# Re-laying the order of work inside an attention group

### What is the reference?

```python
x = x + _L0_xattn_ref(_layernorm(x), ctx_1024, ...)    # two attentions and a feed-forward
x = x + _L0_ffn_ref(_layernorm(x), ...)                # 4 layers of 4 experts
x = x + _L1_xattn_ref(ctx_1024, ctx_1024, _layernorm(x), ...)
x = x + _L1_ffn_ref(_layernorm(x), ...)                # 8 experts and a shared one
...
# _L0_xattn_ref
sa = _mha(input, input, Wq1, bq1, Wk1, bk1, Wv1, bv1, causal=True)
out1 = _layernorm(sa @ Wo1 + bo1 + input, ln1_g, ln1_b)
ca = _mha(out1, encoder_out, Wq2, bq2, Wk2, bk2, Wv2, bv2, causal=False)
out1 = _layernorm(out1 + ca @ Wo2 + bo2, ln2_g, ln2_b)
ff = jax.nn.relu(out1 @ W_ff1 + b_ff1) @ W_ff2 + b_ff2
out = _layernorm(ff + out1, ln3_g, ln3_b)
...
# _mha
scores = jnp.einsum('bhqd,bhkd->bhqk', q, k) / jnp.sqrt(H_DIM)
attn = jax.nn.softmax(scores, axis=-1)
o = jnp.einsum('bhqk,bhkd->bhqd', attn, v)
```

### Which lines change?

Each group's side work is laid out anew over its eight units. The next group's input turn, query projection and key projection stand in units 0, 1 and 2; the output of the group before is turned in unit 2 and projected in unit 3; the feed-forward stands in units 4 to 7, its last product behind unit 7; the value projection stays in unit 5. The copies QH are made one head at a time, in units 1, 3, 4 and 5, and QL one head at a time, in units 2, 4, 6 and 7. VectorE's and GpSimd's steps of the output and the feed-forward move behind the pieces they need, in part into the next group; what the last groups then lack is done behind the loop. The waits for the shared bank follow the new order. No step of the computation is added or left out. The diff, cut to the order of work:

```diff
         LEAD = 4 if ff else 2
-        HEADS_AT = {5: (0, 1, 2), 6: (3,)} if ff else {4: (0,), 5: (1, 2), 6: (3,)}
+        HEADS_AT = {1: 0, 3: 1, 4: 2, 5: 3}
+        LOWS_AT = {2: 0, 4: 1, 6: 2, 7: 3}
...
-                    if u == 1 and not first:
-                        if feed:
-                            transpose_out(g - 1, 1 - par, s.yt_ready, g - 1)
-                        elif cross and not last:
-                            transpose_out(g - 1, 1 - par, s.ct_ready, C0 + g + 2)
+                    if u == 2 and not first:
+                        if not last:
+                            transpose_out(g - 1, 1 - par, s.q_ready, G0 + g + 2)
+                        elif ff:
+                            transpose_out(g - 1, 1 - par, s.f_read, g - 2)
                         else:
                             transpose_out(g - 1, 1 - par, s.v_ready, G0 + g + 1)
-                    if u == 2 and not first:
-                        project_out(g - 1)
-                    if u == 3 and not last:
-                        transpose_x(g + 1, 1 - par)
-                    if u == 4 and ff and not last:
-                        project_q(g + 1, 1 - par)
+                    if u == 4 and feed:
+                        ff_turn(g - 2, par, s.z_read, G0 + g)
+                    if u == 5 and feed:
+                        ff_up(g - 2, 0, s.yt_ready, g - 1)
+                    if u == 6 and feed:
+                        if last:
+                            ff_up(g - 2, 1, s.relu, 2 * g - 3)
+                        else:
+                            ff_up(g - 2, 1, s.v_ready, G0 + g + 2)
 
                     less_maximum(g, u)
                     if u % 2 == 0 and (u or not first):
                         turn_output(*sequence_before(g, u))
 
-                    if u == 0 and feed:
-                        if last:
-                            ff_turn(g - 2, par, s.v_ready, G0 + g + 1)
+                    if u == 0 and not last:
+                        transpose_x(g + 1, 1 - par)
+                    if u == 1 and not last:
+                        project_q(g + 1, 1 - par)
+                    if u == 2 and not last:
+                        if first:
+                            project_k(g + 1, 1 - par, s.q_ready, G0 + g + 2)
                         else:
-                            ff_turn(g - 2, par, s.ct_ready, C0 + g + 2)
-                    if u == 1 and feed:
-                        ff_up(g - 2, 0, s.ot_ready, G0 + g)
-                    if u == 2 and feed:
-                        ff_up(g - 2, 1, s.z_read, G0 + g)
-                    if u == 3 and feed:
-                        if not last:
-                            pe.wait_ge(s.xt_ready, G0 + g + 2)
+                            project_k(g + 1, 1 - par, s.ot_ready, G0 + g)
+                    if u == 3 and not first:
+                        project_out(g - 1, not last)
+                    if u == 5 and not last:
+                        if feed:
+                            project_v(g + 1, 1 - par, s.relu, 2 * g - 3)
+                        elif first:
+                            project_v(g + 1, 1 - par, s.k_read, G0 + g + 2)
+                        else:
+                            project_v(g + 1, 1 - par, s.z_read, G0 + g)
+                    if u == 7 and feed:
                         ff_down(g - 2)
-                    if u == 3 and not ff and not last:
-                        project_q(g + 1, 1 - par)
-                    if u == 4 and not last:
-                        project_k(g + 1, 1 - par)
-                    if u == 5 and not last:
-                        project_v(g + 1, 1 - par)
...
-                    if u == 1 and not first:
+                    if u == 2 and not first:
                         ot_copy(g - 1)
-                    if u == 3 and not last:
+                    if u == 4 and feed:
+                        yt_copy(g - 2)
+                    if u in (5, 6) and feed:
+                        relu(g - 2, u - 5)
+                    exps(g, u)
+                    if u == 0 and not last:
                         xt_copy(g + 1, 1 - par)
-                    if u == 4 and ff and not last:
+                    if u == 1 and not last:
                         q_bias(g + 1, 1 - par)
-                    exps(g, u)
-                    if u == 0 and feed:
-                        yt_copy(g - 2)
-                    if u in (1, 2) and feed:
-                        relu(g - 2, u - 1)
-                    if u == 3 and not ff and not last:
-                        q_bias(g + 1, 1 - par)
-                    if u == 4 and not last:
+                    if u == 2 and not last:
                         k_bias(g + 1, 1 - par)
                     if u in HEADS_AT and not last:
-                        q_heads(g + 1, 1 - par, HEADS_AT[u])
+                        q_heads(g + 1, 1 - par, (HEADS_AT[u],))
...
-                    if u == 2 and not first:
-                        read_output(g - 1)
                     if u % 2 == 0 and (u or not first):
                         gb, b = sequence_before(g, u)
                         normalise(gb, par if u else 1 - par, b)
                         ln_stats(dve, s.li, input_source(g + 2), tin)
                     if u == 1 and ahead:
                         short_aggregate(dve, s.li, LI0 + g + 2, tin)
-                    if u == 4 and ahead:
+                    if u == 3 and ahead:
                         apply_input(g + 2, par)
-                    if norm_out and not first:
-                        if u == 2:
-                            output_stats(g - 1)
-                        if u == 3:
-                            short_aggregate(dve, s.lo, G0 + g - 1, tout)
-                        if u == 5:
-                            apply_output(g - 1)
-                    if u == 1 and ff and some(g - 2):
+                    if u == 1 and norm_out and some(g - 1):
+                        apply_output(g - 2)
+                    if u == 0 and fed:
+                        ff_residual(g - 3, 1 - par)
+                    if u == 3 and fed:
+                        short_aggregate(dve, s.lf, g - 3, tff)
+                    if u == 5 and fed:
                         ff_apply(g - 3)
-                    if feed:
-                        if u == 3:
-                            ff_read(g - 2)
-                        if u == 4:
-                            ff_residual(g - 2, par)
-                        if u == 6:
-                            short_aggregate(dve, s.lf, g - 2, tff)
+                    if u == 5 and norm_out and not first:
+                        output_stats(g - 1)
+                    if u == 6 and norm_out and not first:
+                        short_aggregate(dve, s.lo, G0 + g - 1, tout)
+                    if u in LOWS_AT and not last:
+                        q_low(g + 1, 1 - par, (LOWS_AT[u],))
+                    if u == 3 and not first:
+                        read_output(g - 1)
                     if u == 5 and not last:
                         values(g + 1, 1 - par)
-                    if u in (6, 7) and not last:
-                        q_low(g + 1, 1 - par, (2 * u - 12, 2 * u - 11))
+                    if u == 7 and feed:
+                        ff_read(g - 2)
...
             over_groups(dve, NG, body, LEAD)
+            if norm_out:
+                apply_output(NG - 2)
             normalise(NG - 1, 1, GB - 1)
+            if ff:
+                ff_residual(NG - 3, (NG - 3) % 2)
             read_output(NG - 1)
             if norm_out:
                 output_stats(NG - 1)
                 short_aggregate(dve, s.lo, G0 + NG - 1, tout)
+                if ff:
+                    short_aggregate(dve, s.lf, NG - 3, tff)
                 apply_output(NG - 1)
...
-                if ph == 1 and after_next(g):
+                if norm_out and some(g - 1):
+                    output(g - 2, par)
+                spread(g, par, 2)
+                if ff and some(g - 2):
+                    short_root(pool, s.lf, g - 3, tff, K.eps, K.power)
+                if not last:
+                    k_difference(g + 1, 1 - par)
+                if after_next(g) and ph < 2:
                     source(g + 2, par)
-                spread(g, par, 2)
+                spread(g, par, 3)
+                if not norm_out and not first:
+                    output(g - 1, 1 - par)
+                if ff and some(g - 2):
+                    ff_output(g - 3)
+                if not last:
+                    spread(g + 1, 1 - par, 0)
                 if norm_out and not first:
                     short_root(pool, s.lo, G0 + g - 1, tout, K.eps, K.power)
-                if not norm_out and not first:
-                    output(g - 1, 1 - par)
-                spread(g, par, 3)
-                if ph == 0 and after_next(g):
-                    source(g + 2, par)
-                if not last:
-                    k_difference(g + 1, 1 - par)
```

(81 more changed lines are left out.)

### What did one profiled run look like?

How to read it: one execution, slowest core, us unless ns; L and a number is a source line. 1 busy time by engine, 2 the same in 40 slices (tenths; PEclk the granted TensorE clock), 3 DMA queues, 4 the chain that set the end, 5 groups by cost and what they waited for, 6 DMA issues and landing times. The chain is left out here.

```text
span 1898.7 us, 42605 instructions
## 1 busy us (share of the span) xinstructions
PE 1694.0 (89%) x16282; PEld 1387.9 (73%) x16282; DVE 1050.5 (55%) x3448; ACT 829.9 (44%) x1250; POOL 658.5 (35%) x823
## 2 busy tenths in 40 slices
PE   4998889888865999999999999999999798896778
PEld 3666656655544898899999999999999665664666
DVE  3776745566665665545334544444343356655775
ACT  2554535445421434443444444444444355553443
POOL 2333332234433443446344364333544212121000
PEclk9999978899875999999999999999999789897899
DMA  4000000000002000010000100000000000000000
GB/s 151 3 2 3 2 12 7 12 7 2 2 1 78 1 1 1 0 51 1 1 0 1 51 1 1 0 2 1 1 0 1 23 7 13 6 1 2 6 18 22
DMA packets 18711, 23.58 MB, mean 12 GB/s; under 512 B 1648, under 2 KB 15472, under 8 KB 17520
## 3 DMA queue, kind: packets, MB, share of 16 engines
q1 hardware_dynamic: 18544, 21.28, 3.4%
HBM read 19.18 MB, written 2.10 MB: 11 GB/s over the span
## 5 line engine op out<-in xcount | busy, mean ns | idle before, releaser
L1211 ACT ACTIVATE moe_HT<-ps,moe_B 128x512 f32<-128x512 f32 x512 | 340.7, 691 | 372.4 <-PE ps L1128 371.7
L1141 PEld LDWEIGHTS ps<-moe_W,moe_HT 128*128 128x128 f32 x4096 | 477.6, 192 | 15.5 <-DVE moe_ACC L1306 5.7
L1141 PE MATMUL ps<-moe_W,moe_HT 128*128 128x128 f32 x4096 | 478.7, 275 | 4.0 <-DVE moe_ACC L1306 4.0
L1306 DVE SCALAR_TENSOR_TENSOR moe_ACC<-ps,moe_G,moe_ACC 128x128 f32<-128x128 f32 x384 | 107.9, 343 | 332.7 <-POOL moe_ACC L1387 200.7
L1126 PE MATMUL ps<-moe_XH,moe_WH 128*128 128x512 f32 x512 | 215.6, 421 | 0.0
L1127 PE MATMUL ps<-moe_XH,moe_WL 128*128 128x512 f32 x512 | 203.7, 398 | 0.0
L1128 PE MATMUL ps<-moe_XL,moe_WH 128*128 128x512 f32 x512 | 203.2, 397 | 0.0
L708 DVE TENSOR_REDUCE negm_a<-ps 128x8 bf16<-128x1024 f32 x128 | 156.3, 1221 | 84.4 <-PE ps L367 77.8
L1377 POOL TENSOR_TENSOR moe_ACC<-Y,moe_SG 128x512 f32<-128x512 f32 x32 | 33.3, 1040 | 463.0 <-DVE moe_SG L1294 450.7
L1387 POOL TENSOR_TENSOR moe_ACC<-moe_ACC,moe_TB 128x512 f32<-128x512 f32 x128 | 163.5, 1277 | 15.2 <-POOL moe_TB L1383 10.1
L614 ACT ACTIVATE PT_a<-ps 128x1024 f32<-128x1024 f32 x128 | 130.8, 1022 | 84.7 <-PE ps L409 81.5
(11 more groups left out here) (283 smaller groups left out, 3023.8 us busy)
## 6 DMA issues: line engine op xcount, KB each, us to landing
moe_W<-mw_d SPq DMA_DIRECT2D x6, 1024.0 KB, 5.8
w_first<-mw_d SPq DMA_DIRECT2D x2, 1024.0 KB, 5.7
CS_a<-ctx_d SPq DMA_DIRECT2D x8, 256.0 KB, 2.8
CS_b<-ctx_d SPq DMA_DIRECT2D x8, 256.0 KB, 2.9
out_d<-last_O SPq DMA_DIRECT2D x8, 256.0 KB, 2.2
moe_B<-mb_d SPq DMA_DIRECT2D x4, 256.0 KB, 6.8
rows<-rows_d SPq DMA_DIRECT2D x1, 896.0 KB, 6.9
const<-const_d SPq DMA_DIRECT2D x1, 670.0 KB, 4.0
```

Source lines behind the costliest of these rows:

```text
L1141: ins = pe.matmul(YB[:, e % 2, b * P:(b + 1) * P], HT[:, e % 2, c, b * P:(b + 1) * P], W2[:, l % 2, e, c, :], start=c == 0, stop=c == FC - 1)
L1211: act.activation(HT[:, e % 2, c, :], HB[:, c, :], ACT.Gelu, bias=B1[:, j:j + 1])\
L1306: ins = dve.scalar_tensor_tensor(out=seq(Y, g, b) if e == E - 1 else ACC[:, par, b:b + 1, :], in0=YB[:, e % 2, b * P:(b + 1) * P].unsqueez ...
```

### What were the times without the change?

| | before |
|---|---|
| median of 3 runs | 1894.02 us (1886.78 to 1899.46) |
| profiled execution, its time | 1900.48 us |
| its span in the profile | 1898.7 us |
| TensorE (PE) matmuls busy | 1694.0 us (89%) |
| VectorE (DVE) busy | 1050.5 us (55%) |
| ScalarE (ACT) busy | 829.9 us (44%) |
| GpSimd (POOL) busy | 658.5 us (35%) |
| mean granted clock of TensorE | 0.926 |

### Did it help?

Faster: a run takes 5.3% less time than it did.

| | before | after |
|---|---|---|
| median | 1896.74 us, 4 runs | 1794.69 us, 4 runs (1790.86 to 1797.79) |
| ratio, 95% interval | | 0.9469 [0.9427, 0.9511] |
| profiled execution: time, span | 1900.48, 1898.7 us | 1797.79, 1796.0 us |
| TensorE busy, idle (span less busy) | 1694.0, 204.7 us | 1641.1, 154.9 us |
| mean granted clock | 0.926 | 0.952 |

What follows compares the result with a forecast made beforehand. TensorE was taken to pace the attention loops, standing still at turns between groups. 35.7 us of waits and 14 us of clock made 50 us, less 4 us for uncovered VectorE steps: 1848 us, range 1815 to 1875 us.

Steps and rivals of the forecast that it cites:

- The wait for QL at the turn goes: At turns between attention groups, TensorE's waits for QL, 25.4 us, and QH, 5.7 and 4.6 us, go.
- The moved feed-forward product covers what is left: Middle attention, last unit: 2.05 us of filler against 0.8 to 1.6 us of QL leaves nothing of 3.72 us.
- The pause costs clock, 2 us a turn, 14 us in the middle attention: Seven turns of the middle attention: the pause also costs clock; ending it gains 2 us each, 14 us in all.
- The third attention is not counted, since its waits are smaller: Third attention: its waits are smaller, so no gain from it enters the 1848 us forecast.
- 4 us are lost behind the middle attention's loop: Behind the middle attention's loop: 2 to 3 VectorE steps of 1 to 1.5 us stand uncovered, costing 4 us.
- TensorE's own work is the same, so only the turn gains: Attention loops: TensorE's own work is not reduced; the turns give 35.7 us of waits and 14 us of clock.
- The rival, a shared bank that costs 0.8 us at three hand-overs a group: Shared bank, first three units: three hand-overs of 0.8 us in 24 groups lose 58 us, 1902 us; chance 0.07.

### Why was the prediction right in its mechanism and too small in its size?

The time fell 102 us, from 1896.74 to 1794.69 us (ratio 0.9469 [0.9427, 0.9511]); forecast were 1848 us and a range of 1815 to 1875 us. The main cause is that TensorE, which paces the attentions, stops less at their turns (the passage from one group to the next) and runs less at half clock there. With the same matmuls its idle time fell by 49.8 us. Its busy time fell by 52.9 us, 45.0 us of it in the middle and third attention and behind, where the mean granted clock rose from 0.88 to 0.97, 0.87 to 0.97 and 0.89 to 0.92. Two parts of the change carry it: with the new order alone the kernel took 1838.69 us, with the spread of the query copies (QH, the high part, and QL, the remainder) alone 1856.82 us. The 16.4 us of the first attention came with neither part alone; why it needs both was not tried.

- *The wait for QL at the turn goes.* Right for the most part. 25.4 us of it fell to 5.9 us in the first two attentions, with 2.4 us more at the same step for ScalarE's exponential, and the 5.7 and 4.6 us on QH are gone.
- *The moved feed-forward product covers what is left.* Right, with a help that was not seen. With this move and its later steps alone the kernel took 1869.22 us, 23 us less, and in five groups of the middle attention the spread of QL then added 0.7 us. With the spread alone 11.8 us of waiting for QL stayed there. The help: the new order moves GpSimd's 128x512 steps away from the late pair of QL, which with the new order alone took 1.41 us in place of 3.27 us.
- *The pause costs clock, 2 us a turn, 14 us in the middle attention.* The step is right and its size too small. With unread matmuls put into the wait, QL as late as before, the granted clock rose from 0.90 to 1.00 and five groups took 9.8 us less, so pause and clock go together. But in the whole middle attention the clock gave back some 22 us (an estimate: 0.12 of 231.9 us were lost to it before, 0.03 of 187.5 us after), and busy time fell by 23.0 us. The 6.9 us of busy time in the first attention came at an unchanged 0.95 and are not explained by the clock. The Trainium skill (TensorE: Matmul & The Clock Gate, "HAM oscillation — how this bites in real kernels") says that gaps between bursts of matmuls bring the half clock back and the next burst pays. By that rule, the trace agrees (the first score step took 0.80 us behind the 3.7 us pause and 0.49 us behind the unread matmuls).
- *The third attention is not counted, since its waits are smaller.* This step failed, and is the largest miss: that attention and what follows it took 34.5 us less. Four of its groups went from 114.7 to 97.9 us, 7.5 us of it idle time and 9.3 us busy time, at a clock that rose from 0.91 to 1.00. At each of their turns TensorE had stopped twice, up to 1.0 us for QH and then up to 1.6 us for QL, and ran at 0.88 to 0.94 of the full clock. After the change it stops once, 1.0 to 1.2 us for the exponential or QL, at 1.00. So the waits did not all go; the stop on QH did, and the half clock with it. The spread of the copies alone brought 13.4 of the 16.8 us.
- *4 us are lost behind the middle attention's loop.* Wrong in sign. From its last group's first maximum to the first matmul on the experts' input it took 81.1 us in place of 89.3: the last turn's wait of 3.7 us for QL lies in this stretch and is gone, and TensorE's wait for the last output fell from 9.8 to 7.6 us.
- *TensorE's own work is the same, so only the turn gains.* It was left out that a new order changes the other units too. With the moved product and the spread copies, but the old order otherwise, the kernel took 1832.55 us; the remaining re-laying is worth the other 40 us or so, in all three attentions. In five middle groups TensorE's idle time was 13.2 us in that run and 4.3 us after the whole change: 2.9 us of the difference are waits for VectorE's late maximum, 2.6 us for QL, the rest mostly waits of up to 0.3 us. Which of the remaining moves matters most was not tried.
- *The rival, a shared bank that costs 0.8 us at three hand-overs a group.* It did not come: the bank waits left in the middle groups are 0.3 us each, once a group.

In all, the first two attentions and what follows up to the third were put at 46 us and gave 68.6 us; the third was put at nothing and gave 34.5 us.

### What carries over to other kernels?

Where an engine that paces the kernel stops at a regular turn, price the turn in every loop that has it, the ones with short pauses as well, and add the clock by the granted clock of that loop and not by the longest pause. Look for independent work to move into the pause before making the late producer faster: here moving one 2.0 us product with its later steps did 21.9 of 35.9 us in the loop that had it. Look also at what runs beside the late producer: more than half of its 3.27 us went when GpSimd's steps moved away. When late copies are spread out, check which unit the other engine's steps then pile up in.

### What did the hardware show?

- Short pauses went with half clock. In the third attention two stops at a turn, of at most 1.0 and 1.6 us, went with a granted clock of 0.91; with one stop of 1.0 to 1.2 us at each turn it was 1.00.
- Matmuls whose result nobody reads paid for themselves: 2.79 us of them in a wait of 3.7 us kept the clock at 1.00, and five groups took 9.8 us less.
- Two heads of QL on VectorE took 1.40 us with GpSimd idle and 3.27 us beside its 128x512 steps, one of which took 1.59 us there and 1.27 us in the kernel after. With those steps moved away by the new order alone the two heads took 1.41 us. That the two engines share their way to memory fits the Trainium skill (GPSIMD Engine Reference, "1. Specifications": contention with VectorE instructions that read two SBUF inputs, as this one does).
